# Passes of two key tiles in the first attention of a two-layer adaLN model

## The edit

The loop over key tiles runs in passes of two tiles: both tiles' maxima and scores in the old order, and then the value products of the two tiles of the pass before, in one block. The spreads and the turn move from ahead of a tile's work to behind it, and the first spread from tile 3 to tile 2, so that all three stand between the two tiles of a pass. ScalarE and VectorE follow in the same order.

```diff
-    SLOTS, LAG = 4, 2
+    SLOTS, LAG, PACE = 4, 2, 2
-    QA_STEP, QB_STEP, TURN_STEP = 3, 6, 4
+    QA_STEP, QB_STEP, TURN_STEP = 2, 6, 4
...
             for kt in range(STEPS):
+                for h in range(0, GQ, 2):
+                    s_take((u, kt, h))
                 if kt == QA_STEP and u + 2 < UNITS:
                     s_take(("qa", u + 2))
                 if kt == QB_STEP and u + 1 < UNITS:
                     s_take(("qb", u + 1))
-                for h in range(0, GQ, 2):
-                    s_take((u, kt, h))
...
-            for kt in range(STEPS):
+            for kt in range(0, STEPS, PACE):
+                step_blocks[u, kt] = m_until(BLOCKS + LEAD + GQ * (u * STEPS + kt + 1))
                 if kt == TURN_STEP and u:
                     m_place["turn", u - 1] = len(m_place), 1
-                step_blocks[u, kt] = m_until(BLOCKS + LEAD + GQ * (u * STEPS + kt + 1))
+                step_blocks[u, kt + 1] = m_until(BLOCKS + LEAD + GQ * (u * STEPS + kt + 2))
...
-                for kt in range(STEPS):
-                    if kt == TURN_STEP and u:
-                        turn(u - 1)
-                    if kt == QA_STEP and u + 2 < UNITS:
-                        spread_q(u + 2)
-                    if kt == QB_STEP and u + 1 < UNITS:
-                        spread_q_max(u + 1)
-                    blocks = step_blocks[u, kt]
-                    for x in blocks[0:1]:
-                        max_blocks(x)
-                    scores(u, kt, 0)
-                    for x in blocks[1:2]:
-                        max_blocks(x)
-                    scores(u, kt, 2)
-                    for x in blocks[2:]:
-                        max_blocks(x)
-                    values(u * STEPS + kt - LAG)
+                for kt in range(0, STEPS, PACE):
+                    for k in range(kt, kt + PACE):
+                        blocks = step_blocks[u, k]
+                        for x in blocks[0:1]:
+                            max_blocks(x)
+                        scores(u, k, 0)
+                        for x in blocks[1:2]:
+                            max_blocks(x)
+                        scores(u, k, 2)
+                        for x in blocks[2:]:
+                            max_blocks(x)
+                        if k == TURN_STEP and u:
+                            turn(u - 1)
+                        if k == QA_STEP and u + 2 < UNITS:
+                            spread_q(u + 2)
+                        if k == QB_STEP and u + 1 < UNITS:
+                            spread_q_max(u + 1)
+                    for k in range(kt, kt + PACE):
+                        values(u * STEPS + k - LAG)
```

More of the change, by code:

```diff
@@ L688, in _ @@
                     step = u * STEPS + kt
[L689 to L692, removed]
                     if step >= SLOTS:
@@ L700, in _ @@
                                              scale=SCALE).then_inc(score_free, 1)
+                    if kt == QA_STEP and u + 2 < UNITS:
+                        keep_q(qa, "qa", u + 2)
+                    if kt == QB_STEP and u + 1 < UNITS:
+                        keep_q(qb, "qb", u + 1)
                     if kt == LAG - 1 and u:
@@ L748, in _ @@
                 for kt in range(STEPS):
+                    for x in step_blocks[u, kt]:
+                        find_max(x)
                     if kt == TURN_STEP and u:
                         outputs(u - 1)
-                    for x in step_blocks[u, kt]:
-                        find_max(x)
             outputs(UNITS - 1)
```

## What the kernel has to compute

```python
q = (X @ Wq).reshape(B, S, N_HEADS, HEAD_DIM).transpose(0, 2, 1, 3)      # 1, 32, 1024, 8
k = (X @ Wk).reshape(B, S, N_KV_HEADS, HEAD_DIM).transpose(0, 2, 1, 3)   # 8 heads, repeated 4 times
v = (X @ Wv).reshape(B, S, N_KV_HEADS, HEAD_DIM).transpose(0, 2, 1, 3)
scores = jnp.einsum('bhqd,bhkd->bhqk', q, k) / np.sqrt(HEAD_DIM)
weights = jax.nn.softmax(scores, axis=-1)
out = jnp.einsum('bhqk,bhkd->bhqd', weights, v)
return out.transpose(0, 2, 1, 3).reshape(B, S, N_HEADS * HEAD_DIM) @ Wo
```

## Baseline

| what | value |
|---|---|
| median of three runs | 1267.66 us |
| profiled execution, its own time | 1269.01 us |
| its span | 1267.2 us |
| mean granted TensorE clock | 0.973 |
| TensorE busy | 1189.3 us (94%) |
| VectorE busy | 848.2 us (67%) |
| ScalarE busy | 580.1 us (46%) |

### One profiled run, no edit

One profiled execution on the slowest core, in us unless ns is written; L12 is line 12 of the kernel. 1 busy time (PEld: TensorE's weight loads), 2 busy tenths in 40 slices (PEclk: granted clock), 3 DMA queues, 4 the chain that ended last, 5 costly groups with the idle time before them and its releaser, 6 DMA issues. The chain is left out here.

```text
span 1267.2 us, 15693 instructions
## 1 busy us (share of the span) xinstructions
PE 1189.3 (94%) x5614; PEld 815.6 (64%) x5614; DVE 848.2 (67%) x1239; ACT 580.1 (46%) x791; POOL 230.2 (18%) x214
## 2 busy tenths in 40 slices
PE   7869999999999999889999899999999778999997
PEld 7635545545454554468888587878888546777775
DVE  5577777777777774464555675665657486777776
ACT  2406666666666667442222364553544152333332
POOL 2400101011010100133445000000000043444441
PEclk9859999999999999989999999999999998999999
DMA  3000000000000000121110000000000110111100
GB/s 127 1 0 1 1 1 1 1 1 1 1 1 1 1 1 1 56 71 33 43 50 12 17 18 13 4 12 0 4 1 1 31 34 26 41 41 41 41 33 34
DMA packets 20258, 25.22 MB, mean 20 GB/s; under 512 B 6128, under 2 KB 13040, under 8 KB 20208
## 3 DMA queue, kind: packets, MB, share of 16 engines
q1 hardware_dynamic: 20208, 24.56, 6.2%
HBM read 23.51 MB, written 1.05 MB: 19 GB/s over the span
## 5 line engine op out<-in xcount | busy, mean ns | idle before, releaser
L715 DVE TENSOR_REDUCE ac_mxp<-ps 128x2 f32<-128x1024 f32 (+1 forms) x337 | 316.5, 964 | 94.9 <-PE ps L605 94.8
L699 ACT ACTIVATE ac_p<-ps 128x1024 f32<-128x1024 f32 x256 | 248.4, 1022 | 118.0 <-PE ps L614 117.7
L605 PE MATMUL ps<-a_kk,ac_qa 128*128 128x512 f32 x512 | 196.9, 446 | 19.6 <-DVE ac_mxp L715 19.0
L1190 ACT ACTIVATE e_hh<-e_hf 128x512 fp32r<-128x512 f32 x102 | 64.5, 632 | 239.9 <-DVE e_hf L1224 128.8
L605 PEld LDWEIGHTS ps<-a_kk,ac_qa 128*128 128x128 f32 x512 | 93.0, 199 | 123.2 <-DVE ac_mxp L715 96.7
L614 PE MATMUL ps<-ac_qb,a_kk 128*128 128x512 f32 x512 | 161.6, 399 | 0.2 <-ACT ac_qb L674 0.2
L628 PE MATMUL ps<-ac_p,a_vall 128*32 128x512 f32 x1024 | 136.0, 604 | 0.0
L1230 DVE TENSOR_TENSOR e_hl<-e_hf,e_hh 128x512 fp32r<-128x512 f32 x96 | 79.9, 832 | 75.6 <-ACT e_hh L1190 75.6
L614 PEld LDWEIGHTS ps<-ac_qb,a_kk 128*128 128x128 f32 x512 | 95.3, 189 | 28.0 <-ACT ac_p L699 9.0
L315 PE MATMUL ps<-h_hi,e_wh 128*128 128x512 f32 x272 | 107.8, 396 | 0.0
L315 PE MATMUL ps<-h_lo,e_wh 128*128 128x512 f32 x272 | 107.4, 395 | 0.0
(11 more groups left out here) (270 smaller groups left out, 1942.5 us busy)
## 6 DMA issues: line engine op xcount, KB each, us to landing
e_raw<-in_experts SPq DMA_DIRECT2D x34, 256.0 KB, 2.5
e_raw<-in_experts SPq DMA_DIRECT2D x17, 384.0 KB, 2.9
mo_w<-in_wmod SPq DMA_DIRECT2D x2, 1536.0 KB, 8.4
x_tok<-in_x SPq DMA_DIRECT2D x2, 512.0 KB, 4.2
out_x<-s_o SPq DMA_DIRECT2D x2, 512.0 KB, 3.2
ap_rk<-in_rep_k SPq DMA_DIRECT2D x1, 512.0 KB, 8.8
b_wraw<-in_wq SPq DMA_DIRECT2D x4, 128.0 KB, 2.2
b_wraw<-in_wk SPq DMA_DIRECT2D x4, 128.0 KB, 2.3
```

The source lines that it names most:

```text
L605: last = nc.tensor.matmul(ps[:, bank + i, :], qa[:, u % 2, j * P:(j + 1) * P], kk[g % 2][:, h, half * HALF:(half + 1) * HALF], start=True, ...
L699: nc.scalar.activation(probs[:, step % SLOTS, h:h + 2, :], ps[:, bank:bank + 2, :], ACT.Exp, scale=SCALE).then_inc(score_free, 1)
L715: nc.vector.tensor_reduce(flat[:, p:p + size], ps[:, bank:bank + size, :], AX.X, ALU.max)\
L1190: nc.scalar.activation(hh[:, half, :], hf[:, half, :], ACT.Copy).then_inc(hh_done, 1)
```

## Timing with the edit

The edit cost 1.9% of the run time.

The changed kernel takes 1290.86 us (median of four runs, 1289.91 to 1291.58) beside 1266.61 us for the kernel before (four runs). The ratio is 1.0188, with a 95% interval of 1.017 to 1.0207: slower, by 24.2 us.

A forecast was written before the change was run, and what follows sets the result against it. TensorE was taken to set the first attention's pace, tied to VectorE by the maxima ring. Switches -19 us, hidden spreads -8 us and stalls +35 us gave +8 us: 1276 us, range 1258 to 1292 us.

The forecast's parts named there:

- The value block is the time in which VectorE catches up, and joining two starves the maxima ring: Between joined value blocks, two tiles' maxima (about 5 us of VectorE) stand in some 3.8 us of products; ring holds two takes.
- 35 us of stalls: TensorE's waits for VectorE, plus exposed weight loads, add 0.3 us per tile over about 118 tiles.
- 19 us of saved switches: Joining two tiles' value blocks saves one switch of about 0.3 us per pass, 64 times.
- priced a switch at 0.3 us: Cost of a separate value block beyond its stream of about 0.88 us: slow entry and slow first block behind it.
- 0.20 us of slow entry: Entry to a value block takes 0.66 us after a double maxima block instead of 0.46 us.
- Spreads in the middle of a pass hide, and give 8 us: Spreads moved between a pass's two tiles fall where TensorE waits anyway, which hides perhaps 8 us.
- The turn holds one of the two maxima slots: In the tight stretch the moved turn occupies one of two maxima slots; no separate time given.

## Review

### Why the prediction had the direction and missed the size

The kernel became slower by 24.2 us (1266.61 to 1290.86 us, ratio 1.017 to 1.0207). The main cause is the joined block of value products. TensorE feeds two small rings of PSUM banks, which VectorE (maxima) and ScalarE (exponentials of the scores) empty, and for the 1.85 us of a joined block it fills neither. VectorE runs dry behind it, and then the maxima of two key tiles stand closer together than VectorE finds them, so that TensorE waits in its turn. With the value products joined and nothing else changed, the old kernel took 19.8 us more (ratio 1.0118 to 1.0189). The moved spreads and turn make the rest, 4.4 us on top of the joined block and 9.6 us alone; no run moved the spreads without the turn.

A second way to take it apart: with VectorE's maxima made half as wide the changed order was 8.3 us slower than the old one instead of 24.2 us, and with the exponentials half as wide too it was 5.7 us faster. So the full-width maxima carry about 16 us, the full-width exponentials about 14 us, and the change saves about 6 us where both are short: 16 + 14 - 6 = 24. This split belongs to the order in which the two were taken away, since the rings hold each other's place in TensorE's queue.

The prediction was 1276 us, +8 us, with a range of 1258 to 1292 us that holds the time near its upper end. Point by point:

- *The value block is the time in which VectorE catches up, and joining two starves the maxima ring.* Right. VectorE's idle gaps behind a joined block were 1.06 to 1.53 us, and with the values joined alone TensorE's products stood still for VectorE 15.8 us, against 7.5 us in the kernel before.
- *The joined block: 35 us of stalls against 19 us of saved switches between kinds of products, +16 us.* Near in the sum (19.8 us), less so in its terms. By the timelines a joined block takes 1.85 us instead of 2 x 0.99 us, 0.13 us less, and there is one slow entry of 0.10 us less; over 59 passes that makes an estimated 14 us. With both consumers halved, the 118 tiles with maxima became 9.5 us shorter, though one wait of 0.26 us beyond the pitch stayed in each unit. The prediction priced a switch at 0.3 us because it counted 0.20 us of slow entry behind a double maxima block; with half-width maxima, where that block no longer waits for its bank, it is 0.10 us (0.56 against 0.46 us). The stalls then cost an estimated 34 us (19.8 + 14). But 4.8 us of the 19.8 us lie in the last ten tiles, where no maxima are found and the prediction had no stall.
- *What the switches are.* The Trainium skill (TensorEngine Tiling (Array Packing), Key Properties) says that changing the tiling mode drains TensorE. The traces agree as far as they go: the value products have the form 128*32 among products of 128*128, and a value block starts 0.10 us later behind a score pair than another product would (0.56 against 0.46 us). The value products are also fp32 among fp32r products, so the traces don't tell the form from the type.
- *Spreads in the middle of a pass hide, and give 8 us.* This is the step that failed. (A spread is a product that lays out the queries of a coming unit; the turn transposes a finished one.) Spreads and turn moved alone, with the values of one tile behind each tile as before, cost 9.6 us (ratio 1.0049 to 1.0101), and on top of the joined block they still cost 4.4 us: 12 us of the 16 us by which the sum was short. A spread needs a slot of the score ring, and right behind two score pairs both slots are still being read by ScalarE: it started 0.82 to 0.87 us after the pair instead of 0.46 us, where behind a value block it found its slot free. A stretch in which TensorE waits is a stretch in which the slots are taken, so an insertion that needs such a slot can't fill the wait.
- *The turn holds one of the two maxima slots.* Seen, but given no time in the sum. In the changed kernel the maxima block behind the turn came 1.02 us after it; in the kernel before it was 0.42 us, and in the changed order with half-width maxima 0.49 us.
- *The score ring.* The sum had no term for it. ScalarE is busy for only 46% of the span, which hid that of two exponentials in a row the second ends 0.92 us after the first, while the dense stretch asks for a score slot each 0.7 to 0.9 us. By that this ring nearly keeps up, and it held TensorE where something came on top: of the 15.6 us that half-width exponentials took off the changed order, 9.4 us lay at the 28 spreads and 3.8 us in the last ten tiles. Those ten took 2.34 us a tile before and 2.67 us after, with 0.70 and 0.18 us of waits for ScalarE in a pass; that is 4.2 us of the loss.

That the sum for the joined block came out near is in part luck, since its saving was put too high and its stalls left out the last ten tiles.

### What to carry to other kernels

Where one in-order engine feeds several small rings, a block of other work between the fills is not an overhead: it is the time in which the consumers catch up. Before two such blocks are joined, compare for every ring its depth in consumer time (here about 1.9 us in each) with the length of the joined block (here 1.85 us), and the rate of the dense stretch behind it with each consumer's rate in that stretch, not with its busy share of the span. Work that needs a ring slot itself goes where slots are free, behind the long foreign block, not into the stretch that waits.

### What the runs showed of the hardware that was not expected

With both consumers halved, TensorE was busy in 99.6 of 100 us by its records in the changed order (200 to 300 us), yet the gain of halving the number of switches was only 9.5 us over 118 tiles (373.3 against 363.8 us), 0.16 us for each switch taken out. A short delay need not show as idle time either: a maxima block that waited for its slot started 0.72 us behind its score pair instead of 0.46 us, with no idle time in its row, since the record of the product ahead ends only 0.09 us before it. The distance from start to start shows it.

And a wait costs more than its own length: a double maxima block takes 0.46 us to the next start in a dense sequence (304.85 to 305.31), but 0.57 us behind a wait (306.79 to 307.36 in the changed kernel), about 0.1 us more. The rows of the weight loads show why. In the dense sequence the weights of the product at 304.85 are loaded from 304.63 on; behind the wait load and product start together, at 306.79:

```profile
304.63 0.42 PEld L606 LDWEIGHTS ps<-a_kk,ac_qa 128*128 128x128 f32 x2
...
306.79 0.30 PEld L606 LDWEIGHTS ps<-a_kk,ac_qa 128*128 128x128 f32 x2 [0.66 <-DVE ac_mxp L718]
```

The first maxima block behind a value block shows the same without a wait of its products (318.05 to 318.63, with its weight load at 318.05).
